# Leaving out four waits among GpSimd's row transfers in the first pass of a graph network

## The diff under test

GpSimd no longer waits for DVE's messages between its transfers of a block. Its waits ahead of a block (the filled grid, the loaded rows, the place column) stay.

```diff
             def _(pool):
-                behind = {20: 1, 23: 3, 26: 4, 29: 5}
-
                 def stage(b, i, j):
                     pool.wait_ge(filled[j], i * 32 + 32)
                     pool.wait_ge(row_in[j], i * 16 + 16)
                     pool.wait_ge(place_ready, b + 1)
                     pool.sem_inc(k.pool_steps, 1)
                     for c in range(CB):
-                        if c in behind and not (isinstance(b, int) and b < 1):
-                            pool.wait_ge(val_ready, (b - 1) * NS + behind[c])
-                            pool.sem_inc(k.pool_steps, 1)
                         pool.indirect_dma_start(a["pay_d"][:, :], bass.IndirectOffsetOnAxis(ap=place[j][:, c:c + 1], axis=0),
                                                 row[j][:, c, :], None).then_inc(rows_out[j], 16)
```

## What the kernel has to compute

```python
x = _layernorm(x + _L0_gnn_ref(x, edge_weight, edge_weight_n2, ..., src, dst))
x = _layernorm(x + _L1_gnn_ref(x, edge_index, edge_attr_32, ...))
x = _layernorm(x + _L2_gnn_ref(x, edge_index, ...))
x = _layernorm(x + _L3_gnn_ref(x, edge_index, edge_attr_32, ...))
# in layer 0:
h_low = relu(segment_sum(w_low[:, None] * (x @ W_low)[src], dst, n))
h_high = relu(segment_sum(w_high[:, None] * (x @ W_high)[src], dst, n))
# in layer 1:
seg_sum = segment_sum(edge_attr, row, n); seg_max = segment_max(edge_attr, row, n)
```

## Where the time went without the edit

| | |
|---|---|
| median of 3 runs | 8748.1 us (8746.11 to 8748.68) |
| the profiled execution's own time | 8752.53 us |
| its span in the trace | 8750.9 us |
| busy: TensorE, DVE, GpSimd, ScalarE | 60%, 53%, 49%, 19% |
| the first pass's row transfers (L340) | 1632, 1732.5 us busy, 1149.3 us idle before them |

### Its profile

How to read it: one execution, slowest core, us unless ns; L and a number is a source line. 1 busy time by engine, 2 the same in 40 slices (tenths; PEclk the granted TensorE clock), 3 DMA queues, 4 the chain that set the end, 5 groups by cost and what they waited for, 6 DMA issues and landing times. The chain is left out here.

```text
span 8750.9 us, 138005 instructions
## 1 busy us (share of the span) xinstructions
PE 5214.1 (60%) x48309; PEld 4362.0 (50%) x48310; DVE 4610.7 (53%) x9019; ACT 1642.3 (19%) x3237; POOL 4329.6 (49%) x4139
## 2 busy tenths in 40 slices
PE   2555555455455332334555449898885777777777
PEld 1333333333333222233555338888884666666665
DVE  4555555555555443453544654444444666666663
ACT  1111111111111100021111320000002333333333
POOL 3666666566666455513555513333320565656560
PEclk7677777777777666656666669999995899989895
DMA  3222222222222354421001310000112222233230
GB/s 113 83 86 86 89 87 83 75 86 86 86 87 72 78 102 89 100 26 55 22 22 27 109 19 21 21 22 21 22 16 63 94 94 94 96 97 102 94 97 9
DMA packets 385088, 597.85 MB, mean 68 GB/s; under 512 B 154735, under 2 KB 314531, under 8 KB 369635
## 3 DMA queue, kind: packets, MB, share of 16 engines
q1 hardware_dynamic: 241258, 470.49, 17.0%
q0 software_dynamic: 132896, 116.77, 6.2%
q10 hardware_dynamic: 10454, 4.04, 0.2%
HBM read 517.19 MB, written 211.55 MB: 83 GB/s over the span
## 5 line engine op out<-in xcount | busy, mean ns | idle before, releaser
L340 POOL DMA_INDIRECT pay_d<-row,place x1632 | 1732.5, 1062 | 1149.3 <-issue 536.4
L1864 PE MATMUL g_win<-g_hot,y_part 128*128 128x128 bf16 x14994 | 966.5, 226 | 243.5 <-issue 141.3
L443 PE MATMUL win<-onehot,val 128*128 128x128 f32 x4998 | 815.6, 327 | 417.2 <-issue 201.5
L1864 PEld LDWEIGHTS g_win<-g_hot,y_part 128*128 128x128 bf16 x14994 | 904.0, 102 | 297.9 <-issue 191.2
L443 PEld LDWEIGHTS win<-onehot,val 128*128 128x128 f32 x4998 | 740.1, 234 | 599.9 <-ACT onehot L356 306.7
L1844 POOL DMA_INDIRECT g_x<-xg_d,g_row x459 | 507.6, 1106 | 918.0 <-PE g_win L1864 706.3
L2267 POOL DMA_INDIRECT m_from_src<-from_src_d,m_row x459 | 505.0, 1100 | 822.3 <-PE m_pre L2303 392.3
L546 DVE TENSOR_TENSOR hot<-near_dve,drel 128x896 bf16<-128x896 bf16 x357 | 222.7, 624 | 1016.1 <-remote 743.5
L761 POOL DMA_INDIRECT r_x<-in_x,r_row x459 | 438.2, 955 | 441.4 <-PEq L801 258.6
L1188 POOL DMA_INDIRECT sorted_d<-s_row,s_place x459 | 445.8, 971 | 404.9 <-DVE s_place L1304 223.3
L2270 POOL DMA_INDIRECT m_from_dst<-from_dst_d,m_row x459 | 563.0, 1227 | 139.9 <-issue 135.6
(11 more groups left out here) (434 smaller groups left out, 11023.9 us busy)
## 6 DMA issues: line engine op xcount, KB each, us to landing
m_hot_t<-drow_d SPq DMA_DIRECT2D x52, 1568.0 KB
scan_d<-in_none SPq DMA_DIRECT2D x51, 1034.2 KB
lo_row<-lo_d SPq DMA_DIRECT2D x51, 1024.0 KB
m_grid<-pay_d SPq DMA_DIRECT2D x52, 882.0 KB
pay_d<-in_fill SPq DMA_DIRECT2D x51, 882.0 KB
grid<-pay_d SPq DMA_DIRECT2D x51, 882.0 KB
pay_d<-in_fill SPq DMA_DIRECT2D x51, 648.0 KB
row<-in_pay SPq DMA_DIRECT2D x51, 576.0 KB
```

Source lines behind the costliest of these rows:

```text
L340: pool.indirect_dma_start(a["pay_d"][:, :], bass.IndirectOffsetOnAxis(ap=place[j][:, c:c + 1], axis=0), row[j][:, c, :], None).then_inc(ro ...
L443: last = mm(win[:, :], val[u % 2][:, s, :], onehot[u % 2][:, s, :], start=(u == 0 and s == 0), stop=(u == NS - 1 and s == SUB - 1))
L1864: last = mm(win[:, h, 0:W], k.y[q][:, t, h * P:(h + 1) * P], hot[u][:, s, :], start=(t == 0 and q == 0), stop=(t == NT - 1 and q == 2))
```

## Measured

Slower: a run takes 4.1% more time than it did.

The changed kernel takes 9109.2 us (median of 8 runs, 9097.85 to 9121.73) against 8747.03 us before: a ratio of 1.0413, 95% interval 1.0395 to 1.043, slower by about 362 us.

The account below looks back on a forecast made before the run. The prediction took GpSimd's row transfers and DVE's chain in the first pass, about 55 us per block, 51 blocks, as the bound. A later restart added 160 us: 8748 + 160 = 8908 us, range 8720 to 9090 us.

Parts of the forecast that it names:

- The waits themselves are off the path, so leaving them out saves nothing directly.: GpSimd's first-pass pauses of 2.74 and 8.57 us: last transfer done by about 1622.6, ahead of the place column at 1623.6.
- The restart of the other engines is tied to the end of the unbroken stream.: First pass: DVE, still for 16.76 us, restarts 0.2 us behind GpSimd's pause; read as engines starved while GpSimd streams.
- A bit under half of the six transfers' 7.6 us, 3.2 us a block, 8908 us.: First pass: six more transfers lengthen GpSimd's stream by 7.6 us; 3.2 us a block taken as cost, 160 us in all.
- the upper bound: First pass: restart up to 7.6 us later in each of 50 blocks, 380 us at most.
- From the restart to the place column it takes 19 us.: DVE in a first-pass block: 19 us from its restart at 1604.45 to the place column, shifted later along with the restart.
- The restart comes by its own delay, and its nearness to the pause is chance.: Rival for DVE's first-pass restart: the chain never waited for GpSimd and keeps its length, about 8745 us; within 0.2%: 0.25.

## Afterwards

### Why the direction was right and the size wrong

The main cause: while GpSimd issues row transfers without a break, TensorE's signals to DVE and ScalarE come late, up to 22.8 us, from some 18 to 21 us into a block on, and the last of them get through only when the transfers stop, about 4 us behind the last one. The four waits were of use as a stop. Without them the unbroken stretch grew from 35.9 to 43.6 us a block, and the block from 55.0 to 62.1 us. Over the whole pass the row transfers take 341 us longer from the first to the last, of the 344 us by which the profiled execution grew.

- **"The waits themselves are off the path, so leaving them out saves nothing directly."** Right. GpSimd's pauses are gone, and it now idles 18 to 20 us a block until DVE's next place column.
- **"The restart of the other engines is tied to the end of the unbroken stream."** Right in kind, and shown. With only the wait ahead of transfer 29 left, three transfers later than the first stop before, the stretch was 39.7 us and the block 58.0 us. With a pause made of fills, which waits for nobody, the kernel took 0.9949 of the time before. With fills in place of the transfers the late signals were gone and a block took 44.6 us. But the restart that the prediction took for the proof, DVE's 0.2 us behind GpSimd's pause and 36.1 us into its block, does not show it. In the changed kernel DVE's long wait ended at the same 36.2 us in six of 47 blocks, with six transfers still to come, and in 26 of 47 more than 1 us ahead of the last transfer's end. What waits for the stop in every block are the signals behind it: ScalarE's wait for TensorE's fourth batch moved from 38.9 to 43.9 us into the block to 47.3 to 47.8 us. So the mechanism was right, but that the restart it was read from lay so near the pause was luck.
- **"A bit under half of the six transfers' 7.6 us, 3.2 us a block, 8908 us."** This is the step that failed. Nearly all of it came, 7.1 us a block, and the kernel took 9109 us. The prediction had the upper bound right, 380 us, and halved it because in the first block DVE had restarted in mid-stream. Such restarts are there in the changed kernel too (at 1606.57, with GpSimd streaming until 1612.63), but one late signal does not make a block: the chain needs several of them in turn, and the next one, for the ranks, came at 1616.58, 4.0 us behind the last transfer. An interrupted wait in mid-stream was read as a chain that had been let go.
- **"From the restart to the place column it takes 19 us."** Right for the block it was read from, where DVE stood still once more for 5.63 us in between. From DVE's last wait of more than 3 us it is 14.0 us in the median block before and 13.8 us after. It did not change the size: it is the same on both sides.
- **"The restart comes by its own delay, and its nearness to the pause is chance."** This was the other side, at about 8745 us. For the one restart that it speaks of it may be right, as said above. For the chain it falls: behind the last transfer the changed kernel's DVE goes on after 3.95 to 4.12 us in 8 of 10 blocks, and with an earlier stop it goes on earlier.

What stays open is what in a transfer delays TensorE's signals. It is not the row transfers' data: with an eighth of the rows the signals came later still, 6.6 us behind the last transfer in place of 4.0. It is not a standing backlog in the DMA queues: packets started 0.58 us behind each instruction while a signal waited for 19.6 us. What starts the delay was not separated either. In each of 49 blocks it begins only after the bulk transfers of SyncE, the loads and fills for the next blocks, have begun (3.2 MB within 10 us, from 12 to 13 us into most blocks on); they hold up the row transfers' packets by up to 3.4 us. These alone delay nothing, as with fills in place of the row transfers none of 660 signals was late; whether the row transfers would do it without them, no run shows. Whether TensorE's results or only its signals are late can't be told from the trace, which models the ends of matmuls.

### What to carry to other kernels

A wait that costs its own engine nothing may still be doing something for the others; before it goes, look at what happens on the other engines when it holds. If an idle time's releaser is unknown in the trace, line up its end with the starts and stops of every other engine over many blocks: here the end kept a fixed distance from another engine's last instruction. And when a chain of several signals runs through a disturbed stretch, one signal that gets through is no discount; count the chain's last one.

### What the hardware showed that was not expected

- TensorE's signals came up to 22.8 us late during GpSimd's indirect transfers, while of 437 signals of DVE and ScalarE none was 0.02 us late.
- Smaller transfers made it worse: with 16 rows each instead of 128, issued every 1.15 us instead of 1.27, TensorE's late signals came 6.6 us behind the last one instead of 4.0, and a block took 66.5 us instead of 62.1.
- Breaking the stream early helps: with two breaks, after 10 and 20 transfers, none of 519 signals of TensorE was over 6.5 us late, and the kernel took 0.9882 of the time before, although the breaks took GpSimd 10.6 us in each block.
- The Trainium skill, page "Perfetto Trace Analysis", section "DMA Instruction — SWDGE (GPSIMD)", says that such an instruction's end in the profile is the end of writing descriptors, not of the transfer. The packets agree: they start 0.58 us behind it, and up to 3.4 us behind it while SyncE's bulk transfers pass.
